# Attention sublayers: score products split by partition half, operands awaited in parts, work split per batch row

**Trace summary.** The page is one execution under the profiler, slowest core; times in us unless marked ns, Lnnn a source line. Parts: engine busy times, 40 slices in busy tenths (PEclk is TensorE's granted clock), DMA queues, the critical chain, the costliest instruction groups (busy, mean ns, idle before and its releaser), DMA issues.

```text
span 2244.1 us, 34039 instructions
## 1 busy us (share of the span) xinstructions
PE 1894.5 (84%) x11839; PEld 1063.5 (47%) x11839; DVE 1395.9 (62%) x2389; ACT 923.6 (41%) x1547; POOL 428.4 (19%) x216
## 2 busy tenths in 40 slices
PE   2189999999788442999999988999659999989998
PEld 2013333333345330233333346777428888867776
DVE  4488888882556683988888723111649999951112
ACT  1206666668220030266666763444312222224443
POOL 5100000000004150000000000000029999920000
PEclk9559999999887575699999998999879999979999
DMA  2220101000000002200000000000011111000000
GB/s 68 72 79 27 33 30 32 29 12 11 12 0 0 0 21 81 67 28 27 28 28 27 21 10 29 19 19 9 0 59 57 57 58 57 20 19 20 19 19 19
DMA packets 42257, 68.68 MB, mean 31 GB/s; under 512 B 7138, under 2 KB 19452, under 8 KB 42108
## 3 DMA queue, kind: packets, MB, share of 16 engines
q1 hardware_dynamic: 42108, 66.75, 9.4%
HBM read 43.50 MB, written 15.34 MB: 26 GB/s over the span
## 4 chain that ended last, share of the span: by engine, by line
PE 62%; DVE 15%; POOL 11%; issue 6%; DMA 3%; ACT 1%; SPq 1%; POOLq 0%; DVEq 0%; ACTq 0%; PEldq 0%
PE ps L606 11%; PE ps L1218 10%; POOL ssm_inj L1346 10%; PE ps L595 10%; PE ps L581 10%; PE ps L1210 10%; DVE attn_mx L469 4%; PE ps L1006 2%; DMA attn_KX<-attn_KS 2%; DVE attn_ln_xn_tm L97 1%; ACT attn_prob L388 1%; DVE rwkv_state L896 1%; PE ps L951 1%; PE ps L555 1%; SPq L1619 1%
## 5 line engine op out<-in xcount | busy, mean ns | idle before, releaser
L469 DVE TENSOR_REDUCE attn_mx<-ps 128x1 f32<-128x512 f32 x1056 | 664.3, 683 | 162.1 <-PE ps L581 161.2
L388 ACT ACTIVATE attn_prob<-ps 128x686 f32<-128x686 f32 x768 | 529.7, 740 | 385.6 <-PE ps L595 382.5
L581 PE MATMUL ps<-attn_KX,attn_QX 128*128 128x512 bf16 x1024 | 425.0, 418 | 79.6 <-DMA attn_KX<-attn_KS 77.4
L595 PE MATMUL ps<-attn_QX,attn_KX 128*128 128x343 bf16 x1536 | 345.6, 313 | 9.0 <-issue 6.0
L1346 POOL TENSOR_TENSOR ssm_inj<-ssm_X,ssm_Br 128x1024 f32<-128x1024 f32 x128 | 300.7, 2394 | 68.0 <-DMA ssm_Br<-ssm_BD 68.0
L1431 DVE TENSOR_TENSOR_SCAN ssm_hst<-ps,ssm_inj 128x1024 f32<-128x1024 f32 x128 | 293.1, 2290 | 22.7 <-POOL ssm_inj L1346 15.3
L1180 DVE SCALAR_TENSOR_TENSOR x<-ps,moe_gate_e,x 128x128 f32<-128x128 f32 x256 | 72.3, 344 | 374.8 <-PE ps L1218 374.6
L606 PE MATMUL ps<-attn_prob,attn_VX 128*32 128x343 f32 x3072 | 300.9, 464 | 1.3 <-ACT attn_prob L388 1.0
L1125 ACT ACTIVATE moe_hid<-ps,moe_b 128x512 f32<-128x512 f32 x256 | 175.9, 687 | 236.2 <-PE ps L1210 236.2
L1507 PEld LDWEIGHTS ps<-ssm_w_z,ssm_hst 128*128 128x128 f32 x2048 | 237.5, 193 | 61.0 <-DVE ssm_hst L1431 33.3
L581 PEld LDWEIGHTS ps<-attn_KX,attn_QX 128*128 128x128 bf16 x1024 | 101.3, 99 | 340.7 <-DVE attn_mx L469 223.5
(11 more groups left out here) (294 smaller groups left out, 1224.5 us busy)
## 6 DMA issues: line engine op xcount, KB each, us to landing
ssm_Br<-ssm_BD SPq DMA_DIRECT2D x32, 512.0 KB, 4.9
attn_A<-attn_ast SPq DMA_DIRECT2D x16, 514.5 KB, 3.5
moe_W<-L_ffn_w SPq DMA_DIRECT2D x32, 256.0 KB, 3.1
attn_QX<-attn_QS SPq DMA_DIRECT2D x32, 218.6 KB
attn_KX<-attn_KS SPq DMA_DIRECT2D x32, 200.0 KB
attn_QS<-attn_qp SPq DMA_DIRECT2D x24, 264.0 KB, 3.4
attn_KS<-attn_kp SPq DMA_DIRECT2D x24, 256.0 KB, 3.7
w_skip<-L_attn_skip_proj SPq DMA_DIRECT2D x1, 1024.0 KB
```

The lines of the kernel that those rows point to most:

```text
L388: nc.scalar.activation(prob[n % PR][:, :, :], ps[:, 2 * (n % 2):2 * (n % 2) + 2, 0:QC], ACT.Exp)\
L469: nc.vector.reduce_max(mx[:, k % 2, k // 2:k // 2 + 1], score[k % 3], AX_X).then_inc(score_free, 1)
L581: last = nc.tensor.matmul(score[k % 3], QX[slot][:, head, tile * P:(tile + 1) * P], KX[slot][:, head // 2, half * BANK:(half + 1) * BANK], ...
L595: last = nc.tensor.matmul(bank[2 * p + e][:, 0:QC], KX[slot][:, p, kt * P:(kt + 1) * P], QX[slot][:, 2 * p + e, c * QC:(c + 1) * QC], star ...
```

**Starting point.**

| what | value |
|---|---|
| median of 3 runs | 2246.08 us |
| the profiled execution's own time | 2246.05 us |
| its span | 2244.1 us |
| busy in the span: TensorE, VectorE, ScalarE, GpSimd | 84%, 62%, 41%, 19% |
| mean granted TensorE clock | 0.901 of full speed |
| L469 VectorE maxima, L388 exponentials | 664.3 us, 529.7 us |
| L581, L595, L606 TensorE | 425.0, 345.6, 300.9 us |
| first scores of the first and of the third stage | at 119.4 us, near 883 us |

**Computes.**

```python
def _L0_ffn_ref(x, g_info, W_qkv, W_proj, b_proj):
    qkv = (x @ W_qkv).reshape(Bx, Nx, 3, H, D)          # H, D, REG = 16, 8, 5
    q, k, v = (qkv[:, :, 0], qkv[:, :, 1], qkv[:, :, 2])
    q_pure = q[:, REG:]
    q_n = q_pure / jnp.linalg.norm(q_pure, axis=-1, keepdims=True)
    qg_n = q_g / jnp.linalg.norm(q_g, axis=-1, keepdims=True)
    sim = (qg_n[None, None] * q_n).sum(-1).mean(-1)
    sim = (sim - sim.min()) / (sim.max() - sim.min())
    pos = sim > 0.9
    logits = jnp.einsum('bqhd,bkhd->bhqk', q * scale, k)
    def masked_attn(tok_mask):                          # softmax over registers and one class of keys
        key_mask = jnp.concatenate([jnp.ones((Bx, REG), bool), tok_mask], axis=1)
        l = jnp.where(key_mask[:, None, None, :], logits, -jnp.inf)
        return jnp.einsum('bhqk,bkhd->bqhd', jax.nn.softmax(l, axis=-1), v)
    x_pos, x_neg = masked_attn(pos), masked_attn(~pos)
    reg_out = (x_pos[:, :REG] + x_neg[:, :REG]) * 0.5
    tok_out = jnp.where(pos[:, :, None, None], x_pos[:, REG:], x_neg[:, REG:])
    return jnp.concatenate([reg_out, tok_out], axis=1).reshape(Bx, Nx, Cx) @ W_proj + b_proj

x = x + 0.5 * _L0_ffn_ref(_layernorm(x), ...)           # attention, the first stage
x = x + _L0_attn_ref(_layernorm(x), ...)                # recurrence
x = x + 0.5 * _L0_ffn_ref(_layernorm(x), ...)           # attention, the third stage
...                                                     # experts, state space, experts
```

**Modification.**

- A score product (L577, L581, L595) contracts over the 64 partitions that hold its head instead of all 128, and products are ordered so that neighbours lie on different halves where possible. The maxima are taken in a matching order.
- x arrives in four transfers, each awaited alone; the four attention weights are issued by ScalarE and awaited alone, the others only at the end of the first stage. The preparation of the unit vector moves into the layer norm.
- QS and KS are 64 rows deep, their last rows filled once from small constant tiles; six memsets of QX and KX go. A load brings rows 2 to 63 of a head.
- Mask rows go from MR and CX straight into the tiles, six transfers a quad, no longer through QS and KS.
- Splitting q and k, and its waits, go by batch row; squares move to ScalarE, the products with the unit vector follow the projections tile by tile; the bias sum moves to GpSimd. SyncE's loop over the quads is unrolled.

```diff
-                last = nc.tensor.matmul(score[k % 3], QX[slot][:, head, tile * P:(tile + 1) * P],
-                                        KX[slot][:, head // 2, half * BANK:(half + 1) * BANK], start=True, stop=True)
+                last = nc.tensor.matmul(score[k % 3], QX[slot][side(head), head, tile * P:(tile + 1) * P],
+                                        KX[slot][side(head), head // 2, half * BANK:(half + 1) * BANK], start=True, stop=True)
...
-            for e in range(2):
-                last = nc.tensor.matmul(bank[2 * p + e][:, 0:QC], KX[slot][:, p, kt * P:(kt + 1) * P],
-                                        QX[slot][:, 2 * p + e, c * QC:(c + 1) * QC], start=True, stop=True)
+            for e in (first, 1 - first):
+                last = nc.tensor.matmul(bank[2 * p + e][:, 0:QC], KX[slot][side(e), p, kt * P:(kt + 1) * P],
+                                        QX[slot][side(e), 2 * p + e, c * QC:(c + 1) * QC], start=True, stop=True)
...
+    def turn_of(k):
+        if k >= HALVES - 2:
+            return MC - 1, k % 2
+        m, half, e = k // 4, k // 2 % 2, k % 2
+        return (2 * (m // TPB) + e) * TPB + m % TPB, half
+
+    def side(head):
+        return slice(64 * (head % 2), 64 * (head % 2) + 64)
...
         def load(q, slot):
             for half in range(2):
-                e.dma_start(QX[slot][64 * half:64 * half + ROWS, half::2, :],
-                            QS[bass.ds(q * 4, 4)]
-                            .rearrange("(p e) r n -> e r p n", e=2)[half]).then_inc(loaded[slot], 16)
-                e.dma_start(KX[slot][64 * half:64 * half + ROWS_S, :, :],
-                            KS[bass.ds(q * 4, 4)].rearrange("(p e) r n -> e r p n", e=2)[half])\
-                    .then_inc(loaded[slot], 16)
+                at = 64 * half
+                e.dma_start(QX[slot][at + 2:at + SIDE, half::2, :],
+                            QS[4 * q:4 * q + 4, 2:SIDE, :].rearrange("(p e) r n -> e r p n", e=2)[half]).then_inc(loaded[slot], 16)
+                e.dma_start(KX[slot][at + 2:at + SIDE, :, :],
+                            KS[4 * q:4 * q + 4, 2:SIDE, :].rearrange("(p e) r n -> e r p n", e=2)[half]).then_inc(loaded[slot], 16)
...
+    def mask_rows(e, q, slot):
+        b = q // (NQUAD // B)
+        for half in range(2):
+            at = 64 * half
+            for dst, src in ((QX[slot][at:at + 2, half::2, 0:T], MR[0:2, b * T:(b + 1) * T]),
+                             (QX[slot][at:at + 2, half::2, T:QW], CX),
+                             (KX[slot][at:at + 2, :, :], MR[2:4, b * T:(b + 1) * T])):
+                n = src.shape[1]
+                e.dma_start(dst, src.unsqueeze(1).broadcast_to([2, 2, n])).then_inc(loaded[slot], 16)
...
-        parts(0)
-        e.wait_ge(mrow_ready, 1)
-        e.dma_start(MR.rearrange("k (t p) -> (k t) p", p=P), mrow[:, :]).then_inc(rows_out, 16)
-        e.wait_ge(rows_out, 16)
-        e.wait_ge(consts_out, 16)
-        mask_rows(0)
-        e.wait_ge(parts_out, 16 * (12 + 3 + 1))
...
+        parts(0)
+        e.wait_ge(parts_out[0], 16 * 12)
         load(0, 0)
         load(1, 1)
...
-            nc.gpsimd.memset(KX[i][:, :, :], 1.0).then_inc(zeros_ready, 1)
-            nc.gpsimd.memset(QX[i][:, :, :], 0.0).then_inc(zeros_ready, 1)
             nc.gpsimd.memset(VX[i][:, :, :, :], 0.0).then_inc(zeros_ready, 1)
...
+        for b in range(B):
+            g.wait_ge(high_k, b + 1)
+            nc.gpsimd.tensor_tensor(kf[:, b, :], kf[:, b, :], kpart[0][:, b, :], ALU.subtract).then_inc(rest_k, 1)
+            if b == 1:
+                g.wait_ge(mm_ready, 1)
+                nc.gpsimd.partition_all_reduce(mm2a[:], mm2[:], P, env.rmax).then_inc(mm_all, 1)
+            g.wait_ge(mid_k, b + 1)
+            nc.gpsimd.tensor_tensor(kpart[2][:, b, :], kf[:, b, :], kpart[1][:, b, :], ALU.subtract).then_inc(low_k, 1)
...
-        ch(nc.vector.tensor_tensor(work[:], q_tm[:], q_tm[:], ALU.mult))
-        nc.vector.reduce_sum(n2[:], heads(work[:]), AX_X).then_inc(n2_ready, 1)
-        ch(nc.vector.tensor_tensor(work[:], q_tm[:], env.qg_unit.unsqueeze(1).broadcast_to([P, NT, C]), ALU.mult))
-        ch(nc.vector.reduce_sum(dot[:], heads(work[:]), AX_X))
+        for j in range(8):
+            two = slice(2 * j, 2 * j + 2)
+            v.wait_ge(qk_out, j + 1)
+            nc.vector.tensor_tensor(prod[:, two, :], q_tm[:, two, :], env.qg_unit.unsqueeze(1).broadcast_to([P, 2, C]), ALU.mult)\
+                .then_inc(dotted, 1)
...
+        a.dma_start(MR.rearrange("k (t p) -> (k t) p", p=P), mrow[:, :]).then_inc(rows_out, 16)
+        a.wait_ge(rows_out, 16)
...
+        mask_rows(a, 0, 0)
+        mask_rows(a, 1, 1)
...
-            sp.dma_start(x[:], ins["L0_attn_x"].rearrange("b (t p) c -> p (b t) c", p=P)).then_inc(x_in, 16)
+            for k in range(NCH):
+                sp.dma_start(x[:, 4 * k:4 * k + 4, :], rows[:, 4 * k:4 * k + 4, :]).then_inc(env.x_in[k], 16)
...
-            dve.wait_ge(w_in, 16 * len(loads))
```

More of the change, by code:

```diff
@@ L83, in dve_stats @@
         for k in range(NCH):
+            if arrived:
+                v.wait_ge(arrived[k], 16)
             for t in range(4 * k, 4 * k + 4):
@@ L139 @@
 BIG = 1e30
+SIDE = 64
+LOADS = 10
 Q_PARTS = [0, 0, 1, 1, 0, 2]
@@ L207, in attention @@
     high_k, rest_k, mid_k, low_k = s("high_k"), s("rest_k"), s("mid_k"), s("low_k")
+    squared, dotted, xb_ready = s("squared"), s("dotted"), s("xb_ready")
     n2_ready, rn_ready, mm_ready, mm_all = s("n2_ready"), s("rn_ready"), s("mm_ready"), s("mm_all")
-    masks_ready, masks_t, mrow_ready, cx_ready = s("masks_ready"), s("masks_t"), s("mrow_ready"), s("cx_ready")
-    rows_out, consts_out, parts_out, zeros_ready = s("rows_out"), s("consts_out"), s("parts_out"), s("zeros_ready")
+    masks_ready, masks_t, mrow_ready = s("masks_ready"), s("masks_t"), s("mrow_ready")
+    rows_out, consts_out, zeros_ready = s("rows_out"), s("consts_out"), s("zeros_ready")
+    parts_out = [s(f"parts_out{b}") for b in range(B)]
     loaded = [s(f"loaded{i}") for i in range(SLOTS)]
@@ L245, in rows_of @@
             e.dma_start(dst[b * H:(b + 1) * H, 2 + D * j:2 + D * j + D, 0:width],
[L246 to L250, removed]
+                        part[:, b, 0:width]).then_inc(parts_out[b], 16)
+        if fresh:
+            e.wait_ge(env.fill_ready, 4)
+            e.dma_start(QS[:, ROWS_S:SIDE, :], env.zero_row.unsqueeze(1).broadcast_to([B * H, SIDE - ROWS_S, QW]))\
+                .then_inc(consts_out, 16)
+            e.dma_start(KS[:, ROWS_S:SIDE, :], env.one_row.unsqueeze(1).broadcast_to([B * H, SIDE - ROWS_S, T]))\
+                .then_inc(consts_out, 16)
+            e.dma_start(CX, env.cx[:, :]).then_inc(consts_out, 16)
+            e.wait_ge(consts_out, 48)
         def parts(b):
@@ L259, in parts, with maxima @@
                             rows_of(dst, tiles[part], b, j, width)
[L261 to L267, removed]
[L269 to L275 removed]
         def load(q, slot):
             for half in range(2):
[L279 to L286 removed]
+                at = 64 * half
[3 more added lines that the diff above has]
+                            KS[4 * q:4 * q + 4, 2:SIDE, :].rearrange("(p e) r n -> e r p n", e=2)[half]).then_inc(loaded[slot], 16)
+        def maxima(q, slot):
             e.wait_ge(mT_ready, q + 1)
             e.dma_start(MD[slot].rearrange("j (c p) -> (j c) p", p=P), mT[:, :]).then_inc(m_saved[slot], 16)
[L289 removed]
+            e.wait_ge(m_saved[slot], 16 * (q // SLOTS + 1))
             for half in range(2):
@@ L305, in sp @@
         parts(1)
[L306 to L318, removed]
+        maxima(0, 0)
@@ L319, in sp @@
+        e.wait_ge(parts_out[1], 16 * 12)
+        for q in range(NQUAD - 2):
+            e.wait_ge(st_ready, q * (2 * STEPS) + 1)
+            load(q + 2, (q + 2) % SLOTS)
+            mask_rows(e, q + 2, (q + 2) % SLOTS)
+            maxima(q + 1, (q + 1) % SLOTS)
+            keep(q, q % SLOTS)
+        maxima(NQUAD - 1, (NQUAD - 1) % SLOTS)
+        keep(NQUAD - 2, (NQUAD - 2) % SLOTS)
+        keep(NQUAD - 1, (NQUAD - 1) % SLOTS)
         for slot in range(SLOTS):
             e.wait_ge(a_free[slot], 16 * (4 if slot < 2 else 3))
+    def mask_rows(e, q, slot):
[7 more added lines that the diff above has]
+                e.dma_start(dst, src.unsqueeze(1).broadcast_to([2, 2, n])).then_inc(loaded[slot], 16)
@@ L344, in act, with square @@
+        if fresh:
+            g.wait_ge(env.bproj_ready, 1)
+        nc.gpsimd.tensor_tensor(xb[:], x[:], env.half_bproj.unsqueeze(1).broadcast_to([P, NT, C]), ALU.add).then_inc(xb_ready, 1)
     def act(a):
         ln.act(a)
+        def square(j):
+            a.wait_ge(qk_out, j + 1)
+            nc.scalar.activation(work[:, 2 * j:2 * j + 2, :], q_tm[:, 2 * j:2 * j + 2, :], ACT.Square).then_inc(squared, 1)
         for j in range(8):
@@ L355, in act, with split_k, split_q @@
             last.then_inc(proj_out, 1)
+            if j:
+                square(j - 1)
+        square(7)
+        def split_k(b):
```

(129 more changed lines are left out.)

71 lines of the change are left out of this document (30 added, 41 removed).

**Forecast.** It took TensorE to bound a quad's step by a little, VectorE after the change. Savings of 56 + 8 + 16 + 34, about 114 us, less some for imperfect overlap, gave 2140 us, range 2085 to 2205 us.

**Effect.** Run time went down by 6.8%.

The changed kernel took 2095.14 us (median of 4 runs, 2092.89 to 2098.79), against 2246.1 us for the kernel before on the same chip: ratio 0.9324, 95% interval 0.9313 to 0.9335, or 151 us less. The kernel before, timed again beside the experiments further down, took 2246.74 and 2246.92 us, so their times compare to within about 1 us. The spans of the two profiled executions, 2244.1 and 2097.1 us, differ by 147.0 us; here is where they lie apart. A "group maximum" is the copy of a quad's finished maxima by VectorE, of which each attention stage has eight.

The account below looks back on a forecast made before the run.

Parts of the forecast that it names:

- The quads: Attention steps: split products let VectorE's maxima set the pace, 0.16 us x 24 steps, seven quads in two stages: 56 us.
- VectorE's 1.89 us: In each quad step: the time of three maxima, claimed to become the limit once TensorE needs some 1.5 us.
- the last quad of a stage: Takes no maxima and is limited by TensorE: about 4 us less each, 8 us together.
- The start: First stage, waiting for all weights until 22.6 us: with x in parts it starts near 6 us, 16 us less.
- Ahead of the scores: Before the first scores: split per batch row, earlier load, masks made beside it; 18 us first stage, 16 us third.
- The other side: half clock: Quad steps: TensorE granted half clock, about 2.6 us a step, costing about 170 us, near 2360 us; slower 0.06.

**Why the prediction was right in its mechanism and short in its sum.**

The time forecast was 2140 us, within 2085 to 2205 us; the kernel took 2095.14 us. The sum forecast was 114 us, cut to 106 us; 151 us came. Four parts of the change were tried one by one, and what they were worth, 79 + 16 + 32 + 17 us, comes to 144 of the 151 us.

**Main cause.** Half of the gain is that score products on different halves of the partitions run at the same time. The heads are worked on in groups of four, the quads, and in each of a quad's 24 steps TensorE makes plain score products, whose maxima VectorE takes, and pairs of transposed score products. Before, a step took 2.05 us, nearly all of it TensorE work in a fixed order, and VectorE waited 0.17 us in each. With the products over 64 partitions, a score and a pair product start together, and the time from one quad to the next falls from 49.7 to 44.2 us in most. Putting the whole-partition products back into the changed kernel cost 79 us (2174.37 us); putting the split alone into the kernel before gained 77 us (2170.16 us), 60 of them even with the products in the old order (2186.92 us). The Trainium skill, in TensorEngine Tiling (Array Packing), "Key Properties", says that different tiles can run weight loads and matmuls in parallel; the trace agrees, with both products starting at 208.41 us.

**The quads: right mechanism, 56 us forecast, 70.5 us measured.** The forecast took VectorE's 1.89 us for three maxima as the new limit, so 0.16 us in each of 24 steps. The mis-sized term is this 1.89 us. It is the time of three maxima that stand alone, with the tail of the last. In an unbroken run the next starts before the last is over: eight took 4.86 us. One took 0.69 us, so the spacing is (4.86 - 0.69) / 7 = 0.60 us, and three cost 1.79 us. With that, 22 steps (66 maxima) of 2.05 - 1.79 = 0.26 us give an estimate of 5.7 us a quad, and 5.5 to 6.0 us was measured in eight of the fourteen. The other six gained only 3.7 to 4.8 us, two of them with TensorE at half clock at their start, and so 70.5 us came in all. For the last quad of a stage 4 us was forecast, and 2.3 and 2.5 us came; why it was less stays open.

**The start: 16 us forecast, 22.1 us measured.** That x alone is awaited was right: the norm began at 4.9 us. But the norm had begun at 27.0 us before and not at 22.6 us: the preparation of the unit vector stood between, and the forecast left it out. With all weights awaited again, but that preparation kept inside the norm, the changed kernel took 16 us more (2111.16 us).

**Ahead of the scores: 18 and 16 us forecast, 24.2 and 27.0 us measured.** That the load starts earlier when the split goes by batch row was right, and it is the largest part of this term: with the loads behind both rows the kernel took 32 us more (2127.63 us), 15.2 and 15.4 us of it in the two stages. The path differs from the forecast in one point: the load no longer ends the wait, but the mask rows made beside it, 4.85 us to DRAM and 8.48 us back into the tiles, with the first scores at 73.1 us. What the forecast missed is the memsets on GpSimd, six of them removed and three moved: it has no term for them, but beside them VectorE's normalisation of 16 tiles took 14.6 us where it now takes 4.2 us. In the kernel before (start us, length us, engine, line, operation):

```profile
32.02 14.56 DVE L97 TENSOR_SCALAR attn_ln_xn_tm<-x,attn_ln_mv,attn_ln_rstd 128x128 f32<-128x128 f32 x16
```

With the nine memsets back where they were, the changed kernel took 17 us more (2112.53 us). The Trainium skill, in GPSIMD Engine Reference, "Architecture", says that GpSimd's read and write ports of SBUF are shared with VectorE. The trace agrees that VectorE is slowed beside GpSimd's memsets, 14.54 against 4.19 us, one normalisation up to 3.71 us instead of 0.34, about the length of one memset of QX. The memset itself took 3.76 us beside VectorE's work and 3.61 us without. No run here shows which port it was. How much moving the products with the unit vector and the squares brought was not tried alone; the late load and the memsets, 32 and 17 us, leave about 2 of the 51.2 us for it if they add up.

**The other side: half clock.** The forecast's strongest rival was that TensorE, idle a quarter of each step, would be granted 0.50. Within the quads it was not: from 270 to 295 us it had 1.00. Nor was it idle a quarter of the time: the profile counts it busy 4.8 to 4.9 of each 5 us there. In part the rival did come. The clock fell at the start of two quads of the first stage, behind the rest at their group maxima, and these took 1.5 us longer than the others, 3 us in all. It also fell behind the pause that all engines make once a stage, at the turn of the program's loop over the quads, and there the order of the products matters: with the split alone in the old order it stayed at 0.50 from 310 to 325 us, with the alternating order only from 310 to 315 us, and the old order took 17 us more (2186.92 against 2170.16 us). The rival's price was too low: the forecast took 2.6 us for a step at half clock (2 x 1.28 us, a figure that fits neither a row nor its own 1.5 us of TensorE work a step), and the steps seen at 0.50 took 3.26 us in the old order and 2.84 us in the alternating one. The maxima of the first quad of a stage ran at 0.50 before and after, and it cost little there, as VectorE was busy 38.6 and 39.9 of 40 us in the two stages of the kernel before.

**What to carry to other kernels.**

Products that contract over at most half of the partitions gain nothing one by one; put neighbours in TensorE's order on different halves (here the old order had enough such neighbours at full clock, and the alternating one paid at half clock), and then ask which engine sets the step next. Take that engine's new pace from an unbroken run of its operations, not from batches that each end in a gap: here 0.60 us a maximum, not 0.63 us. A memset on an idle GpSimd is not free while VectorE is on the chain: place it where VectorE waits, or take it away.

**What the runs showed of the hardware that was not expected.**

- The same 16 normalisations took 4.2 us alone and 14.5 us beside GpSimd's memsets, and a single one 0.34 us alone and up to 3.71 us beside a memset of 3.76 us, which itself hardly suffered.
- The loads of QX and KX run on few DMA engines. From 101 to 109 us, loading QX, the kernel before moved 25 GB/s with 7% of its 16 engines' time. With the tiles loaded in 62 rows, in the changed kernel with the first loads behind both batch rows, it was this (stretch, its length, busy us of PE, PEld, DVE, ACT and POOL, granted clock, DMA share, GB/s):

```profile
70.00:86.00 16.00, 0.00 (x0) 0.00 (x0) 0.00 (x0) 0.00 (x0) 0.00 (x0) 0.50 0.13 50
```

  That is 13% of 16 engines, two, at 25 GB/s each. The Trainium skill, in DMA: Bandwidth & Descriptors, "Why a DMA increments its semaphore by 16 and not by 1", says that a transfer uses as many engines, up to 16, as divide the slowest dimension of both its patterns. For the 53 rows of QX before, that is one, and for 62 rows two; both rates agree. For the 50 rows of KX before it is ten, and these transfers were short: the two of a load lie in the peaks around 100 and 110 us (108 GB/s from 109 to 111 us). Now QX goes faster and KX slower, and the wait for the larger load, 19.54 us, is about that for the smaller one, 18.90 us.
- Behind a pause, each of two quads took about 6 us more in the old order of products than in the alternating one (56.04 against 49.86 us, 55.91 against 50.00 us). The granted clock stayed at 0.50 for more steps, and such a step took 3.26 against 2.84 us. At 1.00 the two orders took the same time.
